# Expert weights of a mixture-of-experts kernel: column halves, a second raw buffer in two layers, and a new order of small steps

## The edit

- The loads of the input weights, and the order in which their quarters are split, go by halves of the columns (both row chunks of half of the hidden width) where they went by row chunks. A row of such a load is 2 KB where it was 4 KB. TensorE waits for the first half ahead of the first products and for the second half in the middle.
- In layers 0 and 2 the raw input weights, and the raw output weights, have two buffers, used by turns; layer 3 keeps one.
- In layers 0 and 2 the input loads are issued ahead of the output loads of the same step. All loads also wait for the store of the normalised tokens.
- GpSimd issues the gather for three steps on ahead of the store of the step before, where it stored the current step after the gather.
- On VectorE the low part of the tokens (`low_x`) comes earlier in the last quarter of a full step, and the output weights are split at the end of a quarter, a quarter later than before; on ScalarE the output weights come last in each quarter.

```diff
+            loads_ahead = 2 if lead else 1
+            raw_in = [raw[0:2]] if lead else [[raw[m]] * 2 for m in range(n_in)]
+            raw_out = [raw[2], view(11264, 2048)] if lead else [raw[2]] * 2
...
-                return ((0, 1), (2, 3), (), ()) if next_is_half else ((0,), (1,), (2,), (3,))
+                return ((0, 1), (2, 3), (), ()) if next_is_half else ((), (0,), (1,), (2, 3))
...
+            def quarter(q):
+                at = q % 2 * F + q // 2 * (F // 2)
+                return slice(at, at + F // 2)
...
             def sync(sp):
                 wait_all(sp, routed)
+                sp.wait_ge(*tokens_stored(16))
...
-                        sp.wait_ge(*s_split[m](none_if_first(2 * s.t - 1 + h)))
-                        sp.dma_start(raw[m][:, h * F:(h + 1) * F],
-                                     w_ins[m][bass.ds(e, 1), h * P:(h + 1) * P, :].rearrange("a p f -> p (a f)"))\
-                            .then_inc(s_raw[m][h].sem, 16)
+                        sp.wait_ge(*s_split[m](none_if_first(2 * (s.t - loads_ahead) + 1 + h)))
+                        sp.dma_start(raw_in[m][s.u].rearrange("p (c f) -> p c f", c=DC)[:, :, h * (F // 2):(h + 1) * (F // 2)],
+                                     w_ins[m][bass.ds(e, 1), :, h * (F // 2):(h + 1) * (F // 2)]
+                                     .rearrange("a (c p) f -> p (a c) f", p=P))\
+                            .then_inc(s_raw[m][h][s.u].sem, 16)
...
                     for h in range(2):
+                        if lead and of_in.exists():
+                            load_in(of_in, e_in, h)
                         if of_out.exists():
                             load_out(of_out, e_out, h)
-                        if of_in.exists():
+                        if not lead and of_in.exists():
                             load_in(of_in, e_in, h)
...
+                def step(s):
+                    if s.at(3).exists():
+                        gather(s.at(3))
+                    if not s.first():
+                        store(s.at(-1))
...
                 def hidden(s):
-                    for m in range(n_in):
-                        t_eng.wait_ge(*s_split[m](2 * s.t + 2))
...
                     for p in range(s.n):
                         for m in range(n_in):
+                            if p % (s.n // 2) == 0:
+                                t_eng.wait_ge(*s_split[m](2 * s.t + 1 + p // (s.n // 2)))
...
+                        x_now = q == 3 and not s.at(1).half and s.at(2).exists()
+                        if x_now and not swiglu:
+                            low_x(s.at(2))
                         if s.at(1).exists():
                             first_part(s.at(1), q)
-                        if lead and s.at(1).exists():
-                            for q2 in quarters2(s.at(1).half)[q]:
-                                low2(s.at(1), q2)
-                        if s.at(1).exists():
-                            second_part(s.at(1), q)
+                        if x_now and swiglu:
+                            low_x(s.at(2))
                         for q1 in quarters(s.at(1).half)[q]:
                             if s.at(2).exists():
                                 for m in range(n_in):
                                     low(m, s.at(2), q1)
+                        if s.at(1).exists():
+                            second_part(s.at(1), q)
                         if q == 0 and not s.first():
                             evict_with_bias(s.at(-1))
-                        if q == x_after(s.at(1).half) and s.at(2).exists():
+                        if q == 1 and s.at(1).half and s.at(2).exists():
                             low_x(s.at(2))
+                        if lead and s.at(1).exists():
+                            for q2 in quarters2(s.at(1).half)[q]:
+                                low2(s.at(1), q2)
```

More of the change, by code:

```diff
@@ L1244, in moe @@
             tokens_stored = s_xn_out
-            s_raw = [[signal(f"moe_raw{m}_half{h}", 16 * NT) for h in range(2)] for m in range(n_in)]
-            s_raw2 = [signal(f"moe_raw_w2_half{h}", 16 * NT) for h in range(2)]
+            s_raw = [[[signal(f"moe_raw{m}_half{h}_{u}", 16 * half[u]) for u in range(2)] for h in range(2)] for m in range(n_in)]
+            s_raw2 = [[signal(f"moe_raw_w2_half{h}_{u}", 16 * half[u]) for u in range(2)] for h in range(2)]
             s_xin = [signal(f"moe_x_in{u}", 16 * moved[u], first=0) for u in range(2)]
@@ L1288, in load_in @@
                     for m in range(n_in):
-                        sp.wait_ge(*s_split[m](none_if_first(2 * s.t - 1 + h)))
-                        sp.dma_start(raw[m][:, h * F:(h + 1) * F],
-                                     w_ins[m][bass.ds(e, 1), h * P:(h + 1) * P, :].rearrange("a p f -> p (a f)"))\
-                            .then_inc(s_raw[m][h].sem, 16)
+                        sp.wait_ge(*s_split[m](none_if_first(2 * (s.t - loads_ahead) + 1 + h)))
[3 more added lines that the diff above has]
+                            .then_inc(s_raw[m][h][s.u].sem, 16)
                 def load_out(s, e, h):
-                    sp.wait_ge(*s_split2(none_if_first(2 * s.t - 1 + h)))
-                    sp.dma_start(raw[2][:, h * F:(h + 1) * F].rearrange("p (c o) -> p c o", c=FC // 2),
+                    sp.wait_ge(*s_split2(none_if_first(2 * (s.t - loads_ahead) + 1 + h)))
+                    sp.dma_start(raw_out[s.u][:, h * F:(h + 1) * F].rearrange("p (c o) -> p c o", c=FC // 2),
                                  w2[bass.ds(e, 1), h * F // 2:(h + 1) * F // 2, :].rearrange("a (c p) o -> p (a c) o", p=P))\
-                        .then_inc(s_raw2[h].sem, 16)
+                        .then_inc(s_raw2[h][s.u].sem, 16)
                 def load_b1(s, e):
@@ L1362, in gpsimd, with store @@
                     gather(Step(0, k))
-                def step(s):
-                    if s.at(3).exists():
-                        gather(s.at(3))
+                def store(s):
                     g.wait_ge(*s_stored[s.u](16 * s.moved))
@@ L1374, in step @@
                                              in_=y_rows[:, s.u, n, :], in_offset=None).then_inc(s_stored[s.u].sem, 16)
+                def step(s):
[3 more added lines that the diff above has]
+                        store(s.at(-1))
                 steps(g, step)
+                store(Step(0, NT - 1))
             def tensor(t_eng):
@@ L1444, in output @@
                 def output(s):
-                    t_eng.wait_ge(*s_split2(2 * s.t + 2))
                     t_eng.wait_ge(*s_y[s.u](s.it))
@@ L1453, in output @@
                                 t_eng.wait_ge(*s_hsplit(s.events + f // per_event + 1))
+                            if n == 0 and f % (FC // 2) == 0:
+                                t_eng.wait_ge(*s_split2(2 * s.t + 1 + f // (FC // 2)))
                             ins = product(o, ([z[:, f, n * P:(n + 1) * P] for z in left],
@@ L1487, in high @@
                     if q % 2 == 0:
-                        a.wait_ge(*s_raw[m][q // 2](16 * (s.t + 1)))
+                        a.wait_ge(*s_raw[m][q // 2][s.u](16 * (s.it + 1)))
                     if q == 0:
@@ L1491, in high @@
                             a.wait_ge(*s_hps(s.at(-1).events))
-                    a.copy(in_parts[m][s.u][0].rearrange("p c f -> p (c f)")[:, q * 512:(q + 1) * 512],
-                           raw[m][:, q * 512:(q + 1) * 512]).then_inc(s_hi[m].sem, 1)
+                    a.copy(in_parts[m][s.u][0].rearrange("p c f -> p (c f)")[:, quarter(q)], raw_in[m][s.u][:, quarter(q)])\
+                        .then_inc(s_hi[m].sem, 1)
                 def high2(s, q):
                     if q % 2 == 0:
-                        a.wait_ge(*s_raw2[q // 2](16 * (s.t + 1)))
+                        a.wait_ge(*s_raw2[q // 2][s.u](16 * (s.it + 1)))
                     if q == 0:
@@ L1503, in high2 @@
                     a.copy(out_parts[s.u * lead][0].rearrange("p c o -> p (c o)")[:, q * 512:(q + 1) * 512],
-                           raw[2][:, q * 512:(q + 1) * 512]).then_inc(s_hi2.sem, 1)
+                           raw_out[s.u][:, q * 512:(q + 1) * 512]).then_inc(s_hi2.sem, 1)
                 def high_x(s):
@@ L1553, in activate @@
                             high_gated(s, q - 1)
-                        if not s.half and q == FPAIRS - 1:
-                            high_gated(s, q)
                     elif not s.half:
@@ L1584, in scalar @@
                             activate(Step(0, 0), p)
+                        if swiglu:
+                            high_gated(Step(0, 0), FPAIRS - 1)
                     high_x(Step(0, k))
@@ L1588, in step @@
                     for q in range(4):
-                        for q2 in quarters2(s.at(1).half)[q]:
-                            if s.at(lead).exists():
-                                high2(s.at(lead), q2)
+                        if not lead:
+                            for q2 in quarters2(s.at(1).half)[q]:
+                                high2(s, q2)
```

(12 more changed lines are left out.)

## The computation

```python
# layer 0
h = gelu(x @ w1[e]);  y = h @ w2[e]
# layer 2
h = relu(x @ W1[e] + b1[e]);  y = h @ W2[e] + b2[e]
# layer 3
h = silu(x @ gate_w[e]) * (x @ up_w[e]);  y = h @ down_w[e]
# all: each token's two y are weighted by the router and added to x
```

## The kernel as it stood

| what | value |
|---|---|
| time, median of 3 | 2063.53 us |
| profiled execution: time, span | 2059.23 us, 2057.5 us |
| PE, DVE, ACT, POOL busy, share of the span | 78%, 70%, 43%, 25% |
| layer 0, 260 to 460 us: PE busy, granted clock | 92.4 us of each 100, 0.97 |
| layer 2, 1120 to 1220, 1220 to 1320, 1320 to 1390 us: PE busy | 92.69 of 100, 85.91 of 100, 61.51 of 70 us |
| the same stretches: granted clock | 0.91, 0.93, 0.95 |
| layer 3, 1700 to 1800, 1800 to 1900, 1900 to 2000 us: PE busy | 96.16, 95.42, 98.61 us of 100 |
| the same stretches: granted clock | 1.00, 0.96, 0.99 |
| the same stretches: DVE busy | 85.86, 86.96, 91.21 us of 100 |
| share of the DMA engines, layers 0, 2, 3 | 0.61 to 0.70 |
| gate_w, up_w, down_w load of 512 KB, issue to landing (layer 3) | 5.8, 5.3, 6.1 us |
| longest wait of PE for a token gather, start of layer 2 | 10.8 us |
| DMA share, 1100 to 1110 us (start of layer 2) | 0.89 |

### Profiler output for the unedited kernel

One profiled execution on the slowest core, in us unless ns is written; L12 is line 12 of the kernel. 1 busy time (PEld: TensorE's weight loads), 2 busy tenths in 40 slices (PEclk: granted clock), 3 DMA queues, 4 the chain that ended last, 5 costly groups with the idle time before them and its releaser, 6 DMA issues.

```text
span 2057.5 us, 33125 instructions
## 1 busy us (share of the span) xinstructions
PE 1603.7 (78%) x10588; PEld 1486.5 (72%) x10588; DVE 1444.0 (70%) x2914; ACT 878.0 (43%) x1701; POOL 505.0 (25%) x596
## 2 busy tenths in 40 slices
PE   3886399998488788885764988984797289999993
PEld 3776398988477777774564988884687189999993
DVE  4875777775787466666347777775875669898985
ACT  2441356664234222222213666651342157666761
POOL 2431134443142100000001333332432113323221
PEclk9996699999699689997756999997898589999997
DMA  2001376764300200000014766653001247666654
GB/s 72 1 0 42 121 232 206 236 207 140 101 0 1 77 21 0 0 0 0 1 41 144 228 213 206 210 186 106 11 0 42 97 167 242 212 222 211 249 193 141
DMA packets 152994, 235.66 MB, mean 115 GB/s; under 512 B 18280, under 2 KB 120828, under 8 KB 152892
## 3 DMA queue, kind: packets, MB, share of 16 engines
q1 hardware_dynamic: 141660, 203.74, 30.3%
q0 software_dynamic: 11232, 30.69, 4.5%
HBM read 210.66 MB, written 23.72 MB: 114 GB/s over the span
## 4 chain that ended last, share of the span: by engine, by line
PE 52%; DVE 22%; issue 13%; POOL 5%; DMA 4%; ACT 3%; SPq 1%; DVEq 0%; POOLq 0%; ACTq 0%
PE psum L1382 10%; PE psum L1384 10%; PE psum L1383 10%; PE psum L1822 3%; PE psum L1823 3%; PE psum L1824 3%; PE psum L901 3%; DVE w_parts L1611 3%; POOL probs L486 3%; DVE h_parts L1643 2%; DVE x L1750 2%; PE psum L562 2%; PE psum L2032 1%; DMA arena<-xn_scratch,ids_now 1%; PE psum L913 1%
## 5 line engine op out<-in xcount | busy, mean ns | idle before, releaser
L1382 PE MATMUL psum<-xT_parts,w_parts 128*128 128x256 f32 x1024 | 310.1, 303 | 70.7 <-DVE xT_parts L1625 50.7
L1383 PE MATMUL psum<-xT_parts,w_parts 128*128 128x256 f32 x1024 | 305.5, 298 | 0.0
L1384 PE MATMUL psum<-xT_parts,w_parts 128*128 128x256 f32 x1024 | 304.9, 298 | 0.0
L1382 PE MATMUL psum<-w_parts,h_parts 128*128 128x256 f32 x936 | 272.5, 291 | 3.3 <-DVE w_parts L1619 3.3
L1382 PEld LDWEIGHTS psum<-xT_parts,w_parts 128*128 128x128 f32 x1024 | 213.5, 209 | 77.2 <-issue 67.3
L1384 PE MATMUL psum<-w_parts,h_parts 128*128 128x256 f32 x936 | 265.3, 283 | 0.0
L1383 PE MATMUL psum<-w_parts,h_parts 128*128 128x256 f32 x936 | 265.2, 283 | 0.0
L1611 DVE TENSOR_TENSOR w_parts<-arena,w_parts 128x512 fp32r<-128x512 f32 x368 | 236.5, 683 | 32.8 <-ACT w_parts L1492 32.7
L1492 ACT CAST w_parts<-arena 128x512 fp32r<-128x512 f32 x368 | 210.4, 625 | 111.0 <-DMA arena<-in_L_ffn_gate_w 38.1
L1503 ACT CAST w_parts<-arena 128x512 fp32r<-128x512 f32 x276 | 163.0, 625 | 148.1 <-PE psum L1384 124.6
L1383 PEld LDWEIGHTS psum<-xT_parts,w_parts 128*128 128x128 f32 x1024 | 213.9, 209 | 0.0
(11 more groups left out here) (343 smaller groups left out, 3552.3 us busy)
## 6 DMA issues: line engine op xcount, KB each, us to landing
arena<-in_L_ffn_w SPq DMA_DIRECT2D x92, 512.0 KB, 4.9
arena<-in_L_ffn_W SPq DMA_DIRECT2D x92, 512.0 KB, 5.3
arena<-in_L_ffn_gate_w SPq DMA_DIRECT2D x46, 512.0 KB, 5.8
arena<-in_L_ffn_up_w SPq DMA_DIRECT2D x46, 512.0 KB, 5.3
arena<-in_L_ffn_down_w SPq DMA_DIRECT2D x46, 512.0 KB, 6.1
y_back<-ys_scratch SPq DMA_DIRECT2D x48, 256.0 KB, 3.7
xn_scratch<-arena SPq DMA_DIRECT2D x3, 2048.0 KB, 7.5
arena<-in_L_ffn_b SPq DMA_DIRECT2D x23, 128.0 KB, 4.3
```

What stands on the lines that cost most here:

```text
L1382: t_eng.matmul(o, ah, bh, start=first, stop=False)
L1383: t_eng.matmul(o, ah, bl, start=False, stop=False)
L1384: return t_eng.matmul(o, al, bh, start=False, stop=last)
```

## Forecast, written ahead of the run

TensorE was taken to set the pace in the expert stages, waiting nearly always for the next tokens' low part. 2063.5 - 35 (waits) - 11 (clock) - 2 gave about 2015 us, between 1985 and 2045 in 8 cases of 10.

## Measured

Faster: a run takes 3.0% less time than it did.

The changed kernel took 1998.88 us (median of 4 runs, 1996.37 to 2001.38) against 2060.6 us for the kernel before on the same chip: a ratio of 0.9701, 95% interval 0.9672 to 0.9731, or about 62 us less. The profiled execution took 2001.38 us with a span of 1999.6 us.

A forecast was written before the change was run, and what follows sets the result against it.

The forecast's parts named there:

- TensorE waits for the tokens' low part, and moving that ahead takes most of the wait away: Expert stages of layers 0, 2 and 3: some 35 of 49.6 us go; about 2.8 of each 3.5 us gap.
- A gap also costs clock, worth 11 us: Expert stages: half-speed running after gaps loses about 16 us, of which 11 should come back with the gaps.
- The low part was late because the split of output weights stood ahead of it and that split's cast sat on a late weight load, so the second buffer helps: VectorE: the cast sat 1.83 us on a late load; a second raw buffer lets the load start a step earlier.
- GpSimd's order and the column halves are worth a few us at most: GpSimd's new order and TensorE's start on half of the columns: a gain of a few us at most.
- The beginnings of layers 0 and 2 give a few us back: Starts of layers 0 and 2: two steps' loads in flight at once cost about what GpSimd's order and column halves gain.
- Layer 3's loads with shorter rows might land later and make it slower: Layer 3, no second buffer: loads 0.6 us later on both halves of 23 steps, 2090 us; slower by over 0.5%: 0.05.
- the wrong reading of the late load: VectorE: the output-weight split ahead of the low part was held by its cast's 1.83 us wait for a late load.
- the term for the waits: Expert stages of layers 0, 2 and 3: some 35 of 49.6 us of TensorE's waits for the low part go.

## Looking back

### Why the prediction came out as it did

The main cause: TensorE sets the pace, and in the kernel before it stood still for up to 3.5 us at a time, six to nine times in each expert stage, because VectorE, which works in the order written, took the next tokens' low part last. Moving that one operation ahead, alone, took the kernel from 2060.7 to 2027.7 us, more than half of the gain. The rest of the new order, above all putting off the split of the output weights, together with issuing the input loads ahead of the output loads so that this late split does not hold them up, took it to 2011.3; what each of these gives by itself on top of the first move was not measured. With the gathers ahead of the stores it was 2005.0, with all of the change 1998.9.

Point by point:

- *TensorE waits for the tokens' low part, and moving that ahead takes most of the wait away.* The direction and the place were right. These waits fell from 49.6 to 26.2 us in three layers, 23 us where 35 were forecast; of a gap of 3.50 us 1.7 went in the same step, not 2.8. Nor was the low part nearly the only thing that TensorE waited for: in layer 3 other operations of VectorE and ScalarE made 12.5 us of waits beside its 11.3, and 10.4 of them stayed. The idle time of TensorE in layers 0 and 2 as a whole fell by 32.1 us, since waits that the prediction had not counted shrank too: those for gathers in layer 2 from 15.6 to 11.3 us, and those without a named releaser from 5.1 and 5.6 us to none.
- *A gap also costs clock, worth 11 us.* Right mechanism, sized too small: in the expert stages of layers 0 and 2 the same matmuls took 18.9 us less busy time, with the granted clock at 0.98 and 0.97 where it had been 0.95 and 0.92. The forecast took what half speed lost before at 16 us. The granted clocks before give up to 30, by an estimate that takes one less the clock, times the length: 19.5 us in layer 2 (0.91, 0.93 and 0.95 over 100, 100 and 70 us), 6 in layer 0 (0.97 over 200 us) and 5 in layer 3 (1.00, 0.96 and 0.99 over 100 us each). So the 16 us were probably too few from the start. A gap need not vanish to give clock back: the stretch with one of 1.62 us still ran at 1.00.
- *The low part was late because the split of output weights stood ahead of it and that split's cast sat on a late weight load, so the second buffer helps.* The first half was right, the second wrong. The cast that had waited 1.83 us for its load started at 1228.13 us, but VectorE had begun the split ahead of the low part at 1228.01: the cast belonged to the next step, and VectorE was not waiting at all. With all of the change but the old order, the waits for late output weights in layer 2 fell from 11.8 to 2.3 us and the kernel still took 2052.5 us; with all of it but the second buffers it took 2004.2.
- *GpSimd's order and the column halves are worth a few us at most.* The first was about 6 us: in layer 2, 15.0 us of waits for gathers went and 6.2 us more of waits for the low part came. The second showed no gain (2004.2 us with the column halves, 2005.0 without, neither with second buffers).
- *The beginnings of layers 0 and 2 give a few us back.* They did not: TensorE's first wait for a gather was 11.8 and 11.3 us after, 11.6 and 10.8 before.
- *Layer 3's loads with shorter rows might land later and make it slower.* One did: of the two with shorter rows, up_w landed after 5.8 us in place of 5.3 and gate_w after 4.7 in place of 5.8; down_w, with its rows as before, landed after 5.2 in place of 6.1. It did not make layer 3 slower, which was 7 us shorter to the end. The Trainium skill, "Perfetto Trace Analysis", section DMA Optimizations, says that batching small transfers into larger ones, 2 KB into 4 KB for example, can improve throughput dramatically. The change went the other way with the rows of the input weights, and these landings show no large loss; the two kernels differ in more than the rows, though.
- *What the prediction did not see:* the new order needs the turn of the two loads. The order alone made the kernel slower, 2070.9 us, because each input load stood in the queue behind an output load that waited for its buffer. The 2015 us forecast came near 1998.9 in part by luck: the parts of the change were made together, so the wrong reading of the late load cost nothing, and the term for the waits, 12 us too large, was made up for by the clock, at least 8 us more than forecast, and by waits that were not counted.

The Trainium skill, "TensorE: Matmul & The Clock Gate", section "Architectural detail: the array is 16× 32×32, not 1× 128×128", calls the queue of VectorE strictly first in, first out. The trace agrees: the tokens' high part was ready at 1226.31 us, and the low part started at 1229.21, right behind five operations that it did not depend on.

### What to carry to other kernels

When the engine that sets the pace waits for another one, look at whether that other engine was itself waiting. If its list up to the awaited operation shows no wait, its order is the first suspect: move the awaited operation ahead, by itself, to see what that gives, and then put off what is needed last into the time in which the engine idles. Then look at what the later operation frees, and at what is queued behind the load that waits for it; here the turn of two loads decided between 2071 and 2011 us.

### What was unexpected of the hardware

A gap of 1.62 us left the granted clock of its stretch at 1.00, while after the gap of 3.50 us the next 10 us had 0.84 in the mean. So shortening the gaps gave back much of the clock, 0.97 over layer 2's experts where it was 0.92, though not all gaps went. Layer 3's input loads in two-kilobyte rows, two to a partition, landed about as fast as those in four-kilobyte rows (4.7 and 5.8 us, 5.8 and 5.3 before), although the packets of the whole kernel rose from 152,994 to 176,547.
